# Order of the first two tiles and the last one, the place of the silu table and of one weight piece per chunk, in a two-layer adapter kernel

### What does this kernel compute?

```python
# x: (128, 32, 512) f32; every batch has a language id (0..7) and an adapter id (2..6)
def layer0(x, language_ids, W, Wr, A, B):
    logits = x @ Wr.T + 5.0 * one_hot(language_ids)
    topw, topi = top_k(logits, 2)
    gates = sum(one_hot(topi, 8) * softmax(topw)[..., None], axis=-2)
    h = einsum('btd,erd->bter', x, A)
    return x @ W.T + 2.0 * einsum('bter,bte,eor->bto', h, gates, B)

def layer1(x, W_gate, W_up, W_down, A_*, B_*, lora_indices):    # 512 -> 1376 -> 512, rank 16
    # lora_add(base, inp, A, B) = base + 0.5 * (inp @ A[id].T) @ B[id].T, by the batch's adapter id
    gate = lora_add(x @ W_gate.T, x, A_gate, B_gate)
    up = lora_add(x @ W_up.T, x, A_up, B_up)
    act = silu(gate) * up
    return lora_add(act @ W_down.T, act, A_down, B_down)

x = x + layer0(x, ...)
x = x + layer1(x, ...)
```

### Which lines change?

- `BEHIND` has 3 pieces in place of 4 in chunks 4, 5 and 6; the fourth (`LATE`) is split after the chunk's `y_out` copies on ScalarE and after the `x_lo` splits on VectorE. Pieces 10 and 14 are gate and up weights; piece 18, that of chunk 6, is the last B piece, and SyncE stores it behind the store and the two weight loads of chunk 6.
- The four small loads of `lang_sb` are issued by GpSimd in place of ScalarE. One silu of a single column stands on ScalarE in front of tile 0.
- Tile 0: ScalarE does the first silu before it splits A of tile 1, and VectorE the first `hidden` before it; VectorE takes `t` of tile 0 before the first split of the down weights. In tiles 0 and 1 TensorE does two of the four k of the last product of block 1 ahead of the low-rank parts.
- Last tile: the part of the last down product for block 1, half 0 is moved from the middle to behind `down_summed`, its last f behind the turn of td; the low-rank output of tile 30 is moved behind `down_summed` too.

```diff
--- before.py
+++ after.py
@@ -44,7 +44,9 @@
 NP = len(PIECES)
 NSTAGE = 4
 
-BEHIND = (1, 3, 0, 3, 4, 4, 4, 0)
+BEHIND = (1, 3, 0, 3, 3, 3, 3, 0)
+
+LATE = (0, 0, 0, 0, 1, 1, 1, 0)
 STORES = {"bdn": 2, "bgu": 1}
 
 
@@ -99,6 +101,7 @@
         batch_sb = sb("batch_sb", [1, BATCH], I32)
         t_own = sb("t_own", [P, NA, 2, R1])
         td_own = sb("td_own", [P, NA, R1])
+        one_silu = sb("one_silu", [P, 1])
 
 
         splitting = ExitStack()
@@ -243,13 +246,18 @@
 ...
         def pieces_of(c):
-            first = sum(BEHIND[:c])
+            first = sum(BEHIND[:c]) + sum(LATE[:c])
             return range(first, first + BEHIND[c])
+
+        def late_pieces_of(c):
+            first = pieces_of(c).stop
+            return range(first, first + LATE[c])
 
         def a_parts():
 
@@ -340,7 +348,7 @@
                     sp.wait_ge(x_lo_done, KD * (c + 2))
                     load_wd(2 * (c - NCH + 4))
                     load_wd(2 * (c - NCH + 4) + 1)
-                for n in pieces_of(c + 1):
+                for n in (*late_pieces_of(c), *pieces_of(c + 1)):
                     store_piece(n)
             sp.wait_ge(named_landed, 16)
             for s in range(2):
@@ -399,6 +407,9 @@
                                     pattern=[[-1, P]], channel_multiplier=1).then_inc(consts_done, 1)
             nc.gpsimd.affine_select(out=lower[:], in_=lower[:], compare_op=ALU.is_gt, fill=0.0, base=0,
                                     pattern=[[1, E0], [-1, E0]], channel_multiplier=0).then_inc(consts_done, 1)
+            for j in range(P // SEQ):
+                pool.dma_start(lang_sb[SEQ * j:SEQ * (j + 1), :],
+                               lang[j:j + 1].to_broadcast([SEQ, NCH * SUB])).then_inc(lang_landed, 16)
             nc.gpsimd.memset(earlier[:], 1.0).then_inc(consts_step, 1)
             nc.gpsimd.memset(upto[:], 1.0).then_inc(consts_step, 1)
             nc.gpsimd.iota(ids_col0[:], [[0, 1]], base=0, channel_multiplier=1).then_inc(plan_consts, 1)
@@ -486,9 +497,6 @@
             def load_x(c):
                 act.dma_start(x_in[c % 2][:], x_v[:, :, c * N:(c + 1) * N]).then_inc(x_landed[c % 2], 16)
 
-            for j in range(P // SEQ):
-                act.dma_start(lang_sb[SEQ * j:SEQ * (j + 1), :],
-                              lang[j:j + 1].to_broadcast([SEQ, NCH * SUB])).then_inc(lang_landed, 16)
             for k in range(KD):
                 act.wait_ge(x_first_landed[k], 16)
                 nc.scalar.copy(x_hi[:, k], x_in[0][:, k]).then_inc(x_hi_done, 1)
@@ -582,9 +590,14 @@
                 for m in range(KD):
                     act.wait_ge(l0_summed, KD * c + m + 1)
                     nc.scalar.copy(y_out[:, :, m], acc[:, m].rearrange("p (b t) -> p b t", b=PCH)).then_inc(x1_ready, 1)
+                for n in late_pieces_of(c):
+                    split_hi(n)
                 if c + 3 < NCH:
                     act.wait_ge(x_lo_done, KD * (c + 2))
                     load_x(c + 3)
+
+            nc.scalar.activation(one_silu[:], ident[:, 0:1], ACT.Silu)
+
             def silu(i, s, fb):
 
                 n, par = NB * i + fb, (s + fb) % 2
@@ -652,8 +665,8 @@
                 if at == 0:
                     for q in WD_ORDER[:4]:
                         split_wd_hi(q)
+                    silu(0, s, 0)
                     a_hi(1)
-                    silu(0, s, 0)
                     split_wd_hi(0)
                     silu(0, s, 1)
                     split_wd_hi(1)
@@ -970,6 +983,8 @@
                     for k in range(KD):
                         dve.wait_ge(x_hi_done, KD * c + KD + k + 1)
                         lo(x_lo[:, k], x_in[(c + 1) % 2][:, k], x_hi[:, k], x_lo_done)
+                for n in late_pieces_of(c):
+                    split_lo(n)
             dve.wait_ge(own_done, 2)
 
             def own_t(i, s):
@@ -1078,15 +1093,15 @@
 
             def slot(i, s, at):
                 if at == 0:
-                    split_wd_lo(2)
                     own_t(0, s)
                     turn_t(0)
+                    split_wd_lo(2)
                     split_wd_lo(3)
                     split_wd_lo(4)
                     split_wd_lo(5)
                     dve.wait_ge(y_zeroed, 1)
+                    hidden(0, s, 0, at)
                     a_lo(1)
-                    hidden(0, s, 0, at)
                     split_wd_lo(0)
                     hidden(0, s, 1, at)
                     split_wd_lo(1)
@@ -1198,13 +1213,13 @@
 
             pe.wait_ge(split_lo_done, NP)
 
-            def base(i, s, fb, g):
+            def base(i, s, fb, g, k0=0, k1=KD):
 
                 at = AW + 2 * FO[fb] + g * FN[fb]
                 first = 0 if fb == 0 and g == 0 else at
                 cols = slice(first, at + FN[fb])
                 bank = (gate_ps, up_ps)[g][(s + fb) % 2][:, 0:at + FN[fb] - first]
-                for k in range(KD):
+                for k in range(k0, k1):
                     mm = product(bank, (xs[s][0][:, k], xs[s][1][:, k]), (wg_hi[:, k, cols], wg_lo[:, k, cols]), k == 0, False)
                 return mm
 
@@ -1245,7 +1260,7 @@
             def last_down(f0, f1, h):
 
 
-                pe.wait_ge(last_lo_done, 1 if f0 == FT[0][0] else 2 if f0 == FT[2][0] else 3)
+                pe.wait_ge(last_lo_done, 1 if f0 < FT[1][0] else 2 if f0 >= FT[2][0] else 3)
                 for f in range(f0, f1):
                     for part, w in ((last_hi, 2 * f), (last_hi, 2 * f + 1), (last_lo, 2 * f)):
                         mm = nc.tensor.matmul(last_ps[h], part[:, f], wd[:, w, h * DH:(h + 1) * DH],
@@ -1275,6 +1290,12 @@
                     base(i, s, 0, 1)
                     after(pe, silu_done, NB * i)
                     base(i, s, 1, 0)
+                    if at < 2:
+
+                        if at == 0:
+                            pe.wait_ge(x1_ready, KD * NCH)
+                        after(pe, h1_done, NB * i)
+                        base(i, s, 1, 1, 0, 2)
                     pe.wait_ge(t_turned, i + 1)
                     rank_part(i, s, 0, 0, gate_summed)
                     rank_part(i, s, 0, 1, up_summed)
@@ -1282,7 +1303,7 @@
                         pe.wait_ge(x1_ready, KD * NCH)
                     rank_part(i, s, 1, 0, gate_summed)
                     after(pe, h1_done, NB * i)
-                    base(i, s, 1, 1)
+                    base(i, s, 1, 1, 2 if at < 2 else 0)
                     rank_part(i, s, 1, 1, up_summed)
                     if at >= 2:
                         low_rank_out(i - 2, down_ps, bd_sb, bd_landed, 64 * (i - 2) + 64)
@@ -1300,15 +1321,17 @@
                     last_down(0, FT[0][1], 0)
                     last_down(FT[2][0], NF, 0)
                     turn_last_td(i - 2)
-                    last_down(FT[1][0], FT[1][1], 0)
+
                     pe.wait_ge(adn_lo_done, NT)
                     last_down(0, FT[0][1], 1)
-                    low_rank_out(NT - 2, down_ps, bd_sb, bd_landed, 64 * (NT - 1))
                     pe.wait_ge(adn_lo_done, NT + 1)
                     last_down(FT[2][0], NF, 1)
                     last_down(FT[1][0], FT[1][1], 1).then_inc(down_summed, 1)
+                    low_rank_out(NT - 2, down_ps, bd_sb, bd_landed, 64 * (NT - 1))
+                    last_down(FT[1][0], FT[1][1] - 1, 0)
                 if at == NT + 1:
                     turn_last_td(i - 2)
+                    last_down(FT[1][1] - 1, FT[1][1], 0)
                     low_rank_out(NT - 1, last_ps, last_bd, last_bd_landed, 64)
 
             slots(pe, slot)
```

More of the change, by code:

```diff
@@ L242, in build @@
         last_hi_done, last_lo_done, last_landed = sem("last_hi_done"), sem("last_lo_done"), sem("last_landed")
-        last_bd_landed, last_added, last_stored = sem("last_bd_landed"), sem("last_added"), sem("last_stored")
+        last_bd_landed, last_added = sem("last_bd_landed"), sem("last_added")
+        last_stored = sem("last_stored")
         block = ctx.enter_context(nc.Block())
         def pieces_of(c):
-            first = sum(BEHIND[:c])
+            first = sum(BEHIND[:c]) + sum(LATE[:c])
             return range(first, first + BEHIND[c])
+        def late_pieces_of(c):
+            first = pieces_of(c).stop
+            return range(first, first + LATE[c])
         def a_parts():
```

### What did one profiled run look like?

How to read it: one execution, slowest core, us unless ns; L and a number is a source line. 1 busy time by engine, 2 the same in 40 slices (tenths; PEclk the granted TensorE clock), 3 DMA queues, 4 the chain that set the end, 5 groups by cost and what they waited for, 6 DMA issues and landing times.

```text
span 972.6 us, 19243 instructions
## 1 busy us (share of the span) xinstructions
PE 960.0 (99%) x5358; PEld 861.6 (89%) x5358; DVE 661.2 (68%) x2072; ACT 209.1 (21%) x349; POOL 233.2 (24%) x449
## 2 busy tenths in 40 slices
PE   8999999999999999999999999999999999999997
PEld 6888788899999999999999999999999999999997
DVE  6877765877766666666666666667666666667662
ACT  4424443411111111111111111111111111111110
POOL 2001100122222222132222222222222222222112
PEclk9999999999999999999999999999999999999999
DMA  8747777656566655566666566565555655556543
GB/s 284 245 166 179 223 307 237 203 172 184 175 179 183 182 176 174 177 187 181 184 184 184 173 184 183 177 177 178 174 178 179 178 173 172 171 173 181 171 136 85
DMA packets 95267, 180.14 MB, mean 185 GB/s; under 512 B 22723, under 2 KB 56260, under 8 KB 93956
## 3 DMA queue, kind: packets, MB, share of 16 engines
q1 hardware_dynamic: 49008, 84.41, 28.7%
q10 hardware_dynamic: 29284, 53.07, 17.6%
q0 software_dynamic: 16944, 42.30, 14.8%
HBM read 125.03 MB, written 54.66 MB: 185 GB/s over the span
## 4 chain that ended last, share of the span: by engine, by line
PE 91%; DVE 3%; DMA 3%; issue 1%; ACT 1%; SPq 0%; DVEq 0%; ACTq 0%
PE acc L1233 26%; PE rot L1139 9%; PE rot L1140 9%; PE rot L1141 9%; PE acc L1139 6%; PE acc L1140 6%; PE acc L1141 6%; PE aux L1139 4%; PE aux L1140 4%; PE aux L1141 4%; PE rot L1217 2%; DMA stage<-wgu 2%; PE aux L1217 1%; PE acc L1217 1%; DMA x_scratch<-y_out 0%
## 5 line engine op out<-in xcount | busy, mean ns | idle before, releaser
L1233 PE MATMUL acc<-wd,z_hi 128*128 128x272 f32 x1364 | 226.7, 288 | 0.0
L1233 PEld LDWEIGHTS acc<-wd,z_hi 128*128 128x128 f32 x1364 | 195.4, 189 | 0.7
L1139 PE MATMUL rot<-wg,xs_hi 128*128 128x480 f32 (+3 forms) x384 | 144.1, 375 | 0.4 <-ACT s_sb L594 0.4
L1140 PE MATMUL rot<-wg,xs_hi 128*128 128x480 f32 (+3 forms) x384 | 144.0, 375 | 0.0
L1141 PE MATMUL rot<-wg,xs_lo 128*128 128x480 f32 (+3 forms) x384 | 143.5, 374 | 0.0
L1233 PE MATMUL acc<-wd,z_lo 128*128 128x272 f32 x682 | 140.8, 288 | 0.0
L997 DVE STREAM_TRANSPOSE t_blocks<-t_rep 32x64 f32<-32x64 f32 x512 | 120.9, 236 | 7.7
L1233 PEld LDWEIGHTS acc<-wd,z_lo 128*128 128x128 f32 x682 | 106.2, 188 | 0.0
L475 POOL DMA_DIRECT2D out<-res x124 | 62.2, 502 | 181.9 <-DVE res L1057 164.3
L443 POOL DMA_DIRECT2D xt_in<-x_scratch x128 | 69.0, 539 | 148.4 <-issue 148.4
L1008 DVE STREAM_TRANSPOSE t_blocks<-td_rep 32x32 f32<-32x32 f32 x480 | 97.4, 203 | 7.2
(11 more groups left out here) (236 smaller groups left out, 1600.7 us busy)
## 6 DMA issues: line engine op xcount, KB each, us to landing
act_scratch<-y ACTq DMA_DIRECT2D x31, 704.0 KB, 4.3
z<-act_scratch ACTq DMA_DIRECT2D x124, 176.0 KB, 3.7
b_sb<-b_scratch SPq DMA_DIRECT2D x128, 128.0 KB, 2.5
b_sb<-b_scratch SPq DMA_DIRECT2D x128, 120.0 KB, 2.4
b_sb<-b_scratch SPq DMA_DIRECT2D x128, 96.0 KB, 2.5
x_scratch<-y_out SPq DMA_DIRECT2D x8, 1024.0 KB, 8.2
xt_in<-x_scratch POOLq DMA_DIRECT2D x128, 64.0 KB, 2.4
xt_scratch<-yx POOLq DMA_DIRECT2D x32, 256.0 KB, 2.3
```

The source lines that it names most:

```text
L1139: nc.tensor.matmul(out, wh, xh, start=first, stop=False, skip_group_check=True)
L1140: nc.tensor.matmul(out, wh, xl, start=False, stop=False, skip_group_check=True)
L1233: mm = nc.tensor.matmul(down_ps[h], part[:, f], wd[:, w, h * DH:(h + 1) * DH], start=(f == 0 and part is z_hi and w == 0), stop=False, ski ...
```

### How fast was the old version?

| | us |
|---|---|
| median of 3 runs (lowest to highest) | 976.84 (975.72 to 977.81) |
| the profiled execution | 974.43, its span 972.6 |
| PE busy | 960.0 (99%) |
| DVE busy | 661.2 (68%) |
| ACT busy | 209.1 (21%) |
| POOL busy | 233.2 (24%) |
| ScalarE splits the fourth piece of chunk 4 from | 96.43 |
| SyncE issues the store of piece 18; the gathers for tile 0, from and to | 134.4; 148.16, 158.32 |
| start of the first product of tile 0; of tile 1 | 160.19; 178.55 |
| end of the last product; of the last addition | 967.68; 968.48 |

### Faster or slower?

New time over old: 1.0096, so slower.

The changed kernel takes 986.9 us (median of 6 runs, 985.23 to 987.58); the kernel before took 977.28 us beside it (6 runs, 975.72 to 978.64). The ratio is 1.0096, with a 95% interval of 1.0083 to 1.0109. The profiled execution took 987.28 us, its span is 985.0 us.

A forecast was written before the change was run, and what follows sets the result against it. TensorE was taken to bound the kernel, busy 960.0 of 972.6 us, so only gaps counted: 3.4 us closed less 3.2 us opened saves 0.2 us, giving 976.2 us, range 973.0 to 979.5.

The forecast's parts named there:

- 3.4 closed: Gaps of TensorE the change removes: 1.2 in chunk 4, 0.4 and 1.3 in the first tiles, 0.5 at the end.
- 3.2 opened: New waits from the late store of chunk 6's piece: 1.3 us lost at tile 0, 1.9 us at tile 1.
- the wait ahead of tile 0: Start of tile 0: its split would end near 160.3 where TensorE wants it at 159, 1.3 us lost.
- the pace of the products: All products: no term for it; the change can only close gaps or open new ones on TensorE.
- The step that priced the late store: Chunk 6's stored piece: issued near 144, landed near 152, GpSimd's loads at tile 0 about 158; 1.3 us lost.
- Tile 1, priced at 1.9: SyncE's gathers begin near 154, last x1 store slips to about 164, tile 1 lands some 3 us later: 1.9 lost.
- The gap in layer 0's chunk 4: Product on hg waits behind ScalarE's fourth weight piece; with the piece behind y_out it goes, 1.2 us saved.
- The waits of tiles 0 and 1 for the silu and for st: First tiles: silu first and its table ahead save 0.4 us; earlier t and two more k save 1.3 us.
- The end: Last tile: 1.5 us of products fill idle 0.8 and 0.5 us, but tile 30's sum precedes td: 0.5 us saved.

### Why was the prediction wrong?

The prediction was 976.2 us, 0.2 us of gain from 3.4 closed and 3.2 opened, with a range of 973.0 to 979.5. (Taken from the median of 976.84 us, these terms give 976.6; the forecast is 0.4 us below its own sum.) Measured were 986.9 us against 977.28. Two steps failed: the wait ahead of tile 0, priced at 1.3 us, was 5.0 us with 2.7 more at the lower clock behind it, and the pace of the products, taken as unchanged, cost 4.6 us in the loop.

**The main cause is the late weight piece of chunk 6 together with the addresses.** The split of that piece behind the chunk's output copies sent its store out at 145.28, behind the store of the chunk's layer 0 output (x1) and two weight loads; GpSimd waits for this store before it loads tile 0, and TensorE idled 5.0 us. With this piece alone back in its place, in the changed kernel with a silu buffer of 64 bytes, the kernel took 971.59 us and not 978.97: 7.4 us. The new silu buffer of 4 bytes shifted all later buffers by 32 bytes: added alone to the kernel before, it took the time from 977.28 to 982.44 us, 5.2 us. In the changed kernel, 64 bytes in place of 4 gave 7.9 us back, 986.9 to 978.97. The new order of the last tile cost 1.6 us (971.59 against 970.0 with the old order).

**The step that priced the late store had the right mechanism and too small a size.** It took the store to land near 152, GpSimd's loads to be in at about 158, and 1.3 us to be lost at tile 0, plus 1.9 at tile 1. The store landed at 153.1, 1.1 us later. From there the prediction allowed 6 us for tile 0 to land, and it took 10.0: GpSimd needed 3.7 us, to 156.81, to read four batch numbers and compute addresses, 2.3 us to issue the four loads, and the last load took 4.05 us to land. The trace before shows the first of these already: the same store went out at 134.4, landed 4.0 us later, and the first load was issued at 141.80, 3.4 us behind that. So tile 0 landed at 163.1, and the wait was 5.0 us, not 1.3. Tile 1, priced at 1.9, waited 0.5 us only, though the x1 store ahead of it slipped to 166.05 and not 164: tile 0 was itself late and slow. The Trainium skill, page "DMA: Bandwidth & Descriptors", section "Queues, rings and completion order", states that descriptors of one issuing queue are consumed in ring order on each DMA engine; the trace agrees as far as it goes: behind 2 MB of other transfers on SyncE's queue the store took 7.84 us, where in its old place it took 4.0 us before the change and 4.2 with the piece put back.

**The clock was no term of the sum.** In the window from 160 to 165 us TensorE was busy for 0.51 us, and from 165 to 170 it was granted 0.50 and not 1.00 (1.2 GHz in place of 2.4). The first block of tile 0 took 7.2 us in place of 4.5, 2.7 us more, which is over half of the wait that led to it. With the late piece put back the wait was gone, and the clock stayed at 1.00 there. This agrees with the Trainium skill, page "TensorE: Matmul & The Clock Gate", section "Part 1: The HAM clock gate", by which idleness takes the engine from 2.4 to 1.2 GHz.

**The addresses were in no step at all.** The prediction counted the silu's table load and not the buffer that the silu writes. It said that the change can only close or open gaps; the loop over tiles had none in either trace, and lost 4.6 us through the pace of its products: 25.23 us a tile in place of 25.07. The 4-byte buffer alone, added to the kernel before, gave the same 25.23.

**The gap in layer 0's chunk 4 closed and opened again in chunk 5.** I credited 1.2 us for it: TensorE waits there for hg_lo, the low part of the gated low-rank activations, which VectorE splits behind the chunk's fourth weight piece. The trace after has no such wait near 100 us, but one of 1.11 us at 119.94 in chunk 5, and the waits for hg_lo sum to 1.4 us against 1.5. VectorE's split of hg_lo in chunk 5 begins at 119.19, and before the change at 119.01: TensorE came sooner, the split did not. Earlier in that chunk VectorE waits for m_row, a row of the plan made on the chip, and goes on at 108.39 (before: 107.07), although its load was issued 3.4 us earlier; whether this is what holds the split back was not tried apart. Nothing was gained here.

**The waits of tiles 0 and 1 for the silu and for st, the low-rank activations turned for the product with B, closed, 1.7 us, and most of it was lost ahead of tile 1.** With the late piece put back and the silu buffer at 64 bytes, tiles 0 and 1 took 18.28 and 16.50 us against 18.36 and 17.39 before, 1.0 us less, part of it from the faster products; 1.7 us of new waiting stands between them, because the low split of tile 1 on VectorE is not ready sooner: it begins 17.5 us behind the start of tile 0, and before the change 17.2.

**The end was priced on TensorE only.** I gave it 0.5 us, and up to the last product it gave 0.8. But tile 30's output sum moved behind the last down product too, and GpSimd's four stores of it ran from 976.72 to 979.0, beside the last output: from the last product's start to the end of the span it took 7.3 us and not 5.2, and with TensorE's old order alone put back 5.16 again. SyncE's stores of the last tile come 1.24 us behind the start of the last product with either order, and the stores of the last microseconds land 1.6 to 1.9 us after issue before and after, so neither makes the 2.1 us. The span ends 6.0 to 6.2 us behind the end of GpSimd's last store issue in all eight traces, and this moved by 2.3 us against the last product; what fills the 6 us is open.

With the late piece of chunk 6 and the last tile's order put back and the silu buffer at 64 bytes, the kernel takes 970.0 us, 7.3 less than before. The two traced spans differ by 4.8 us: 3.5 are the loop's, (25.07 - 24.95) x 29, which go with the addresses, and 1.1 stand in tiles 0 and 1. So the intended reorderings show 1.1 us there; the 2.5 us by which the medians differ more are not placed.

### What carries over to other kernels?

Before work is moved later, follow its result to everything that waits for it, on other engines and at the far end of transfers, and price what each waiter does next (address reads, issue, landing, then the clock after an idle stretch), not the one wait. A new buffer on the chip is also a move of every buffer behind it: when an untouched loop changes its pace, compare the addresses, and try a padded buffer before explaining the rest. Work that leaves the last chain of one engine can still be the last to be stored.

### What did the runs show of the hardware that was not expected?

The pace of the gate and up products (type f32r, with the activations xs as the stationary operand) changed with the place of the buffers, and xs is the buffer that the runs point to. With all buffers behind the weights wg moved by 0, 32, 64 and 128 bytes a tile of the loop took 25.07, 25.23, 24.95 and 24.94 us. With xs moved by 32 bytes and what follows by 128, it took 25.25 us, in one execution. Products of 512 columns followed each other at 233 ns (0 and 32 bytes) or 229 ns (64 and 128), those of 480 at 215 to 217 ns or, with 32 bytes, 220; the down products, whose operands moved as well, took 8.3 us for 66 both before and after. Which part of the machine this is stays open, and so does why 0 and 128 bytes differ, since wg, the moving operand, kept its place in all of them. The Trainium skill, page "SBUF — State Buffer", section "Operand start alignment", states that an fp32 operand must start at a multiple of 4 bytes; all of these starts fulfil that, and they do not run equally fast.
